# Pre-layernorm windowed attention and ternary feed-forward on one core: GpSimd's copy of the first head's global keys ahead of its weight split, and the last two output tiles sent one by one

## The chip, the core and the metric

One core of a Trainium2 chip runs the whole program in one launch. The metric is the device time of one execution, in microseconds (us); where several executions are given, their median counts. The engines work side by side and meet at semaphores: PE (TensorE, matmuls; PEld is its weight load), DVE (VectorE), ACT (ScalarE), POOL (GpSimd) and SP (SyncE, which here only issues DMAs).

## The reference

```python
def attn(hidden, Wq, Wk, Wv, Wo):            # hidden 1 x 1024 x 256, 16 heads of 128
    q, k, v = (hidden @ W for W in (Wq, Wk, Wv))      # per head: 1024 x 128
    local = abs(q_pos - kv_pos) < 32
    glob = (q_pos < 16) | (kv_pos < 16)               # 16 global positions
    scores = q @ k.T * 128 ** -0.5 + where(local | glob, 0, -inf)
    return concat_heads(softmax(scores) @ v) @ Wo

def ffn(x, w1, b1, w2, b2):                  # w1 1024 x 256, w2 256 x 1024
    # bit_quant(w): w/mean(|w|) rounded and clipped to -1, 0, 1
    return gelu(x @ bit_quant(w1).T + b1) @ bit_quant(w2).T + b2

x = x + attn(layernorm(x), Wq, Wk, Wv, Wo)
x = x + ffn(layernorm(x), w1, b1, w2, b2)
```

## The kernel before

The 1024 rows are eight tiles of 128. Everything that is multiplied is carried as two 16-bit parts, a high one and a low one, so that each product is three matmul passes (`PASSES`). The heads go in eight pairs; within a pair a phase `(p, a)` attends head `a` and, beside that, projects the keys (K0, K1), queries (Q0, Q1) and values (V0, V1) of the next head. Pairs 1 to 5 are a hardware loop, the others are written out. Every engine has its own program, written by hand in order, and waits on semaphores; no scheduler reorders anything.

The keys of a head lie in tiles of 144 columns: 128 own keys and, behind them, a copy of the 16 global keys, so that one matmul scores a tile against both. GpSimd makes these copies (`globalkeys`, one instruction, L411, output `k`): it reads the first 16 keys of tile 0 and writes them behind all eight tiles, high and low part, and then raises `s_kg`. TensorE's `scores` (L1218) of a new head wait for that.

GpSimd also splits the next head's weights into the two parts (`split`): a scaled f32 copy (L427, tile `wsc`), the high part (L428, tile `wsp`) and the low part by subtraction (L431), which raises `s_wsp`. The projection of the next head, block K0 (L1195), waits for `s_wsp`. `globalkeys` is called inside `split`, between the high and the low part.

At the start the first head is projected by hand-placed blocks in the order of `FIRST`: K0, Q0, V0, K1, V1, Q1. Ahead of Q1 stand the first two `scores`:

```python
pe.wait_ge(s_pjlo, 3)      # low parts of K0, Q0, K1 written
pe.wait_ge(s_vlo, 1)       # low part of V0
pe.wait_ge(s_kg, 1)        # global keys copied
scores(0, 0)
scores(0, 1)
project(name, n % 2, 0, 0, PARTS[name[0]])      # Q1 of the first head
```

Then `phase(0, 0)` begins: a small transpose of the row maxima of the next weights (L1303, waits for DVE's `largest`, L742), `scores(0, 2)`, and block K0 of the second head, which waits for `s_wsp` of the first call of `split`, `split(1, 1, None, None)`.

On DVE `least` (L822) takes the minimum of a tile of scores, `low` (L835) writes the low part of the probabilities. SP's `turn` (L343) waits for two tiles' `low` and issues the DMA that transposes their probabilities from `ph` to `pt`; between its turns SP issues the DMAs of neighbouring values (L332, L333) and of the next weights (L312). TensorE's `attend` (L1233) waits for `pt`.

At the end TensorE makes the eight output tiles one after another (`down`, L1514), DVE adds the residual (`final`, L1141, raises `s_fin`), and SP sends the tiles in four DMAs of two tiles, 256 KB each (L381).

Of the kernel before, what the change touches and what calls it, by code (L numbers as in the profile page):

```python
# [33 lines left out]

def build(nc, x_in, wq_in, wk_in, wv_in, wo_in, w1_in, b1_in, w2_in, b2_in, out):
    _, S, D = x_in.shape
    DH = 128
    NH = wq_in.shape[1] // DH
    F = w1_in.shape[0]
    ST, KC, FC = S // P, D // P, F // P  # L40
# [43 lines left out]
    def ended(step):  # L84
        return [name for name, _, end in step if end == PARTS[name[0]]]
# [5 lines left out]
    out_v = out.rearrange("a (t p) d -> (a p) t d", p=P)  # L91
# [3 lines left out]
    with ExitStack() as ctx:  # L95
        def sb(name, shape, dt=F32):
            return ctx.enter_context(nc.sbuf_tensor(name, shape, dt))
# [4 lines left out]
        def sem(name):  # L102
            return ctx.enter_context(nc.semaphore(name))
# [3 lines left out]
        xn = sb("xn", [P, ST, D])  # L107
# [86 lines left out]
        s_out = sem("s_out")  # L194
# [65 lines left out]
        s_fin = sem("s_fin")  # L260
# [17 lines left out]
        def vs(p, a, i):  # L278

            return NV + p * (2 * NV) + a * NV + sum(n[0] == "V" for n in ORDER[a][:i])  # L280
# [5 lines left out]
        def unit(p, a, t):  # L286
            return p * (2 * ST) + a * ST + t
# [19 lines left out]
        @block.sync  # L307
        def _(sp):
            def load(h, a):

                for m in range(3):
                    sp.dma_start(wst[:, a, m, :, :], w_v[m][:, :, bass.ds(h * DH, DH)]).then_inc(s_w[a], 16)  # L312

            for i in range(2):
                sp.dma_start(x_sb[:, i * (ST // 2):(i + 1) * (ST // 2), :],
                             x_v[:, i * (ST // 2):(i + 1) * (ST // 2), :]).then_inc(s_x[i], 16)
            load(1, 1)
            sp.dma_start(wo_st[:, :, :], wo_in.rearrange("(h p) n -> p h n", p=P)).then_inc(s_wo, 16)
            sp.dma_start(b1c[:, :], b1_in.rearrange("(f p) -> p f", p=P), allow_slow_non_contiguous=True).then_inc(s_wo, 16)
            sp.dma_start(b2r[:, :], b2_in.rearrange("(a d) -> a d", a=1).to_broadcast([P, D])).then_inc(s_wo, 16)  # L320

            def globalvalues(a, n):

                sp.wait_ge(s_vlo, n + 1)
                for l in range(2):
                    sp.dma_start(vext[0:NG, a, l, :, :],
                                 v[0:NG, a, l, 0:1, :].to_broadcast([NG, ST, DH])).then_inc(s_vx[a], 16)

            def besidevalues(a, n):

                sp.wait_ge(s_vlo, n)
                sp.dma_start(vext[NG:NG + HALF, a, :, 1:ST, :], v[P - HALF:P, a, :, 0:ST - 1, :]).then_inc(s_vx[a], 16)  # L332
                sp.dma_start(vext[NG + HALF:EXT, a, :, 0:ST - 1, :], v[0:HALF, a, :, 1:ST, :]).then_inc(s_vx[a], 16)  # L333

            def turn(p, a, t):

                n = unit(p, a, t)
                sp.wait_ge(s_lo, n + 4)
                sp.sem_inc(s_due[3], 1)
                if not (p is 0 and a == 0):  # L340
                    sp.wait_ge(s_pv, n - 4)
                    sp.sem_inc(s_due[3], 1)
                sp.dma_start_transpose(pt[:, t:t + 2, :, :].rearrange("p t l (b q) -> p (t l b) q", b=2),  # L343
                                       ph[:, t % 4:t % 4 + 2, :, :].rearrange("p t l k -> p (t l k)")
                                       ).then_inc(s_pt[t // 2], 16)

            def phase(p, a, loads, projects):
                for s in range(ST):
                    if s % 2 == 0:
                        turn(p, a, s)  # L350
                    if p is LAST - 1 and a == 0:
                        sp.dma_start(w1st[:, s, :], w1_in[s * P:(s + 1) * P, :]).then_inc(s_w12[0], 16)
                    if p is LAST - 1 and a == 1:
                        c, n = divmod(s, 4)
                        sp.dma_start(w2st[:, c, n * D:(n + 1) * D],
                                     w2_in[c * P:(c + 1) * P, n * D:(n + 1) * D]).then_inc(s_w12[1], 16)
                    if s == 0:
                        besidevalues(a, vs(p, a, 0))
                    if s == 0 and loads:
                        sp.wait_ge(s_wsp, p * 2 + a + 2)  # L360
                        load(p * 2 + a + 3, 1 - a)
                    if projects and s == 5 + a:
                        globalvalues(1 - a, vs(p, a, 0))

            sp.wait_ge(s_z, 3)
            sp.wait_ge(s_wlo, 2)
            sp.wait_ge(s_wsp, 1)
            load(2, 0)
            globalvalues(0, 0)
            phase(0, 0, True, True)  # L370
            phase(0, 1, True, True)
            with sp.Fori(1, LAST - 1) as p:
                phase(p, 0, True, True)
                phase(p, 1, True, True)
            phase(LAST - 1, 0, True, True)
            phase(LAST - 1, 1, False, True)
            phase(LAST, 0, False, True)
            phase(LAST, 1, False, False)
            for i in range(ST // 2):
                sp.wait_ge(s_fin, 2 * i + 2)  # L380
                sp.dma_start(out_v[:, 2 * i:2 * i + 2, :], xn[:, 2 * i:2 * i + 2, :]).then_inc(s_out, 16)  # L381
            sp.wait_ge(s_out, 16 * (ST // 2))


        @block.gpsimd
        def _(pool):
# [16 lines left out]
            def globalkeys(a, first):  # L403

                if first is None:
                    pool.wait_ge(s_pjlo, 1)
                else:
                    pool.wait_ge(s_klo, first + 1)
                    pool.sem_inc(s_due[1], 1)
                rows = k[:, a, :, 0:ST * KS].rearrange("p l (t c) -> p l t c", c=KS)  # L410
                nc.gpsimd.tensor_copy(rows[:, :, :, P:KS],  # L411
                                      rows[:, :, 0:1, 0:NG].to_broadcast([P, 2, ST, NG])).then_inc(s_kg, 1)

            def split(h, a, projected, first):
                pool.wait_ge(s_inv, h * 5 + 5)
                if projected is None:
                    if h > 0:
                        pool.wait_ge(s_wsp, h)
                else:
                    pool.wait_ge(s_wsp, h)  # L420
                    pool.wait_ge(s_pj, projected)
                pool.sem_inc(s_due[1], 1)
                w = wst[:, a, :, :, :].rearrange("p m c n -> p m (c n)")
                by = rw[:, a, :].rearrange("p (m n) -> p m n", n=1).to_broadcast([P, 3, KC * DH])
                hi = wsp[:, a, 0, :, :, :].rearrange("p m c n -> p m (c n)")
                lo = wsp[:, a, 1, :, :, :].rearrange("p m c n -> p m (c n)")
                nc.gpsimd.tensor_tensor(wsc[:, :, :], w, by, ALU.mult).then_inc(s_wk, 1)  # L427
                nc.gpsimd.tensor_tensor(hi, w, by, ALU.mult).then_inc(s_wk, 1)  # L428
                globalkeys(1 - a, first)
                pool.wait_ge(s_wk, h * 2 + 2)  # L430
                nc.gpsimd.tensor_tensor(lo, wsc[:, :, :], hi, ALU.subtract).then_inc(s_wsp, 1)  # L431

# [71 lines left out]

            firstvalues()
            split(1, 1, None, None)

            def pair(p):
# [3 lines left out]
            def nexthead(h, a, projected, first):  # L512
                rowscales(h, a)
                split(h, a, projected, first)
# [11 lines left out]
            nc.gpsimd.tensor_tensor(woz[:, :], wom[:, :], invv[:, :], ALU.mult).then_inc(s_womx, 1)  # L526
            outputs(LAST - 1, 0, 0)
            split(NH - 1, 1, blk(LAST - 1, 1, 0), ks(LAST - 1, 1, 0))
            outputs(LAST - 1, 0, 1)
            pool.wait_ge(s_womx, NPAIR + 4)  # L530
# [1032 lines left out]
```

## Time and profile before

| what | value |
|---|---|
| median of 3 executions | 354.2 us (353.01 to 356.05) |
| the profiled execution's own time | 354.04 us |
| its span, first to last instruction | 352.3 us |
| busy share of the span: PE, DVE, ACT, POOL | 94%, 81%, 64%, 54% |
| mean granted TensorE clock | 0.99 of full |

The profiled execution lies 0.2 us from the median. 1.7 us of its time lie outside the span. A timeline row gives the start of an instruction in us from the span's start, how long it took, its engine, its line, what it writes and reads, and in brackets how long the engine had been idle before it and what ended that. A matmul's duration contains its way through the array; from one block's start to the next block's start is what it costs.

### The profile page before, as it was taken

Reading aid. Unit: us, or ns where it says so; the run is one execution under the profiler, and the core shown is the slowest. Engines: PE = TensorE matmul, PEld = TensorE weight load, DVE = VectorE, ACT = ScalarE, POOL = GpSimd, SP = SyncE. Lnnn points to the kernel's source line nnn. Section 1 sums busy time; section 2 is a strip of 40 time slices with the busy share of each in tenths; the row PEclk is TensorE's granted clock in tenths of the full one; section 3 lists DMA queues with packets and bytes.
Section 4 is the critical chain, followed back from the end, with each engine's and each line's share of the span. In section 5 each row is a group of like instructions: output and inputs, shape, how many; then the busy total and the mean of one; then the engine's idle time right before and its main releaser. Section 6 shows DMA issues by size and latency. Waiting matters only on the chain. (4 is left out here: it accounts for less than half of the span.)

```text
span 352.3 us, 11607 instructions
## 1 busy us (share of the span) xinstructions
PE 329.6 (94%) x3935; PEld 243.4 (69%) x3935; DVE 283.9 (81%) x920; ACT 225.8 (64%) x605; POOL 188.6 (54%) x227
## 2 busy tenths in 40 slices
PE   7757899999999999999999999999998999999976
PEld 2334568676867857777686786758677889767645
DVE  7974978788888988989889898989897895448582
ACT  1533787787789778878878877787785205242450
POOL 4213648367485846848566683749999902200300
PEclk9996999999999999999999999999999999999999
DMA  8900836475354545536355363855537200000002
GB/s 237 264 16 0 143 82 140 93 134 127 86 132 91 134 111 124 130 69 161 89 132 127 82 160 84 205 146 143 132 80 92 59 2 0 2 2 0 33 7 83
DMA packets 95534, 34.62 MB, mean 98 GB/s; under 512 B 74896, under 2 KB 95504, under 8 KB 95504
## 3 DMA queue, kind: packets, MB, share of 16 engines
q1 hardware_dynamic: 94688, 33.84, 41.3%
q10 hardware_dynamic: 816, 0.39, 0.4%
q8 instruction: 18, 0.29, 0.4%
q14 instruction: 12, 0.10, 0.1%
HBM read 11.67 MB, written 1.05 MB: 36 GB/s over the span
## 5 line engine op out<-in xcount | busy, mean ns | idle before, releaser
L1195 PE MATMUL pj<-xT,wsp 128*128 128x512 f16 x372 | 92.2, 384 | 2.6 <-DVE xT L781 1.8
L1195 PEld LDWEIGHTS pj<-xT,wsp 128*128 128x128 f16 x372 | 33.5, 98 | 34.0 <-issue 3.6
L1202 PE MATMUL pj<-wsp,xT 128*128 128x128 f16 x744 | 46.7, 219 | 0.4 <-DVE v L812 0.3
L1233 PE MATMUL oo<-pt,v 128*128 128x128 f16 (+1 forms) x384 | 42.2, 219 | 3.9 <-DMA pt<-ph 2.2
L1202 PEld LDWEIGHTS pj<-wsp,xT 128*128 128x128 f16 x744 | 42.7, 98 | 0.7 <-DVE v L812 0.5
L1233 PE MATMUL oo<-pt,vext 80*128 80x128 f16 (+1 forms) x384 | 42.3, 218 | 0.0
L494 POOL TENSOR_TENSOR ot<-of,ot 128x496 f32 (+3 forms) x30 | 34.2, 1141 | 7.2 <-POOL ot L491 7.2
L597 ACT ACTIVATE ss<-ss,mn 128x208 f32<-128x208 f32 x64 | 25.9, 405 | 17.9 <-DVE mn L822 17.2
L491 POOL CAST ot<-of 128x496 f32 (+3 forms) x30 | 18.6, 619 | 33.0 <-ACT of L613 33.0
L822 DVE CUSTOM_DVE_ANT_0 ss<-ss,mask,sc 128x208 f32<-128x208 f32 x64 | 27.8, 435 | 8.8 <-PE ss L1218 8.4
L597 ACT ACTIVATE tp<-tp,mn 128x208 f32<-128x208 f32 x64 | 26.2, 409 | 10.4 <-DVE mn L822 9.5
L1218 PEld LDWEIGHTS tp<-k,q 128*128 128x128 f16 x384 | 25.1, 98 | 11.1 <-issue 2.8
L1218 PE MATMUL ss<-k,q 128*128 128x144 f16 (+1 forms) x384 | 28.7, 213 | 3.8 <-POOL k L411 3.8
L1218 PEld LDWEIGHTS ss<-k,q 128*128 128x128 f16 x384 | 23.2, 99 | 10.2 <-issue 6.5
L822 DVE CUSTOM_DVE_ANT_0 tp<-tp,mask,sc 128x208 f32<-128x208 f32 x64 | 27.8, 434 | 2.9 <-PE tp L1218 2.4
L605 ACT ACTIVATE ph<-tp,ri 128x208 f16<-128x208 f32 x64 | 24.2, 432 | 8.2 <-DVE ri L830 7.0
L427 POOL TENSOR_TENSOR wsc<-wst,rw 128x768 f32<-128x768 f32 x15 | 22.0, 1468 | 13.9 <-DVE invv L765 10.6
L1218 PE MATMUL tp<-k,q 128*128 128x144 f16 (+1 forms) x384 | 28.4, 211 | 0.0
L1233 PEld LDWEIGHTS oo<-pt,v 128*128 128x128 f16 x384 | 23.6, 98 | 5.0 <-DMA pt<-ph 2.6
L605 ACT ACTIVATE ph<-ss,ri 128x208 f16<-128x208 f32 x64 | 24.3, 431 | 4.3 <-DVE ri L830 3.1
L471 POOL TENSOR_TENSOR ge<-ge,gri 64x1024 f32<-64x1024 f32 x8 | 15.1, 1887 | 22.2 <-DVE gri L950 22.2
L1233 PEld LDWEIGHTS oo<-pt,vext 80*128 80x128 f16 x384 | 26.8, 98 | 0.0
(182 smaller groups left out, 763.3 us busy)
## 6 DMA issues: line engine op xcount, KB each, us to landing
vext<-v SPq DMA_DIRECT2D x32, 112.0 KB, 2.3
wo_st<-in_L_attn_Wo_dram SPq DMA_DIRECT2D x1, 2048.0 KB, 11.4
wst<-in_L_attn_Wk_dram SPq DMA_DIRECT2D x15, 128.0 KB, 2.3
wst<-in_L_attn_Wq_dram SPq DMA_DIRECT2D x15, 128.0 KB, 2.3
wst<-in_L_attn_Wv_dram SPq DMA_DIRECT2D x15, 128.0 KB, 2.4
x_sb<-_attn_hidden_states_dram SPq DMA_DIRECT2D x2, 512.0 KB, 5.3
vext<-v SPq DMA_DIRECT2D x32, 32.0 KB, 2.1
pt<-ph SPq DMA_TRANSPOSE x64, 2.8
```

The source lines that it names most:

```text
L427: nc.gpsimd.tensor_tensor(wsc[:, :, :], w, by, ALU.mult).then_inc(s_wk, 1)
L471: nc.gpsimd.tensor_tensor(ge[:, :], ge[:, :], by, ALU.mult).then_inc(s_gn, 1)
L491: nc.gpsimd.tensor_copy(o[:, 0, :], of[:, quad, lo:512]).then_inc(s_ohi, 1)
L494: nc.gpsimd.tensor_tensor(o[:, 1, :], of[:, quad, lo:512], o[:, 0, :], ALU.subtract).then_inc(s_olo, 1)
L597: nc.scalar.activation(sq[t % 4][:, 0:KEYS], sq[t % 4][:, 0:KEYS], ACT.Exp, bias=mn[:, b:b + 1], scale=-1.0, accum_out=rs[:, b:b + 1]).the ...
L605: nc.scalar.activation(ph[:, t % 4, 0, 0:KEYS], sq[t % 4][:, 0:KEYS], ACT.Copy, scale=ri[:, t % 2:t % 2 + 1]).then_inc(s_hi, 1)
L822: V.tensor_tensor_reduce(out=sq[t % 4][:, 0:KEYS], in0=sq[t % 4][:, 0:KEYS], in1=mask[:, var(t), :], scale=sc[:, a:a + 1], scalar=3e38, op ...
L1195: last = mm(bk[bank], wsp[:, a, lw, m, c, :], xT[:, c, lx, i * 512:(i + 1) * 512], start=n == 0, stop=n == len(passes) - 1)
L1202: last = mm((bk[bank] if to is None else to)[:, t * P:(t + 1) * P], xT[:, c, lx, (i * 4 + t) * P:(i * 4 + t + 1) * P], wsp[:, a, lw, MV, c ...
L1218: last = mm(sq[t % 4][:, c:c + n], q[:, a, lq, c0:c0 + P], taken(lk), start=i == 0, stop=i == 2)
L1233: last = mm(dst, w, m, start=i == 0, stop=i == 5)
```

## The change

Two things are moved. In the first call of `split` (the only one with `first` being `None`), `globalkeys` is called ahead of all three split instructions instead of between the second and the third; the other 15 calls of `split` stay as they are. And the last two output tiles, 6 and 7, go out in a DMA each of 128 KB as soon as each is written; the other six go in pairs as before.

```diff
-            for i in range(ST // 2):
-                sp.wait_ge(s_fin, 2 * i + 2)
-                sp.dma_start(out_v[:, 2 * i:2 * i + 2, :], xn[:, 2 * i:2 * i + 2, :]).then_inc(s_out, 16)
-            sp.wait_ge(s_out, 16 * (ST // 2))
+            for t, end in ((0, 2), (2, 4), (4, 6), (6, 7), (7, 8)):
+                sp.wait_ge(s_fin, end)
+                sp.dma_start(out_v[:, t:end, :], xn[:, t:end, :]).then_inc(s_out, 16)
+            sp.wait_ge(s_out, 16 * 5)
...
                 pool.sem_inc(s_due[1], 1)
+                if first is None:
+                    globalkeys(0, None)
                 w = wst[:, a, :, :, :].rearrange("p m c n -> p m (c n)")
...
                 nc.gpsimd.tensor_tensor(wsc[:, :, :], w, by, ALU.mult).then_inc(s_wk, 1)
                 nc.gpsimd.tensor_tensor(hi, w, by, ALU.mult).then_inc(s_wk, 1)
-                globalkeys(1 - a, first)
+                if first is not None:
+                    globalkeys(1 - a, first)
                 pool.wait_ge(s_wk, h * 2 + 2)
                 nc.gpsimd.tensor_tensor(lo, wsc[:, :, :], hi, ALU.subtract).then_inc(s_wsp, 1)
```

On GpSimd, at the start of the program, before: the first head's value weights (L462 to L465), then the second head's split with the copy inside it.

```order
L462 TENSOR_TENSOR wsc<-wst,rw 128x256 [waits s_inv,s_mask]
L463 TENSOR_TENSOR wsp<-wst,rw 128x256
L465 TENSOR_TENSOR wsp<-wsc,wsp 128x256 [waits s_wk]
L427 TENSOR_TENSOR wsc<-wst,rw 128x768 [waits s_inv,s_wsp]
L428 TENSOR_TENSOR wsp<-wst,rw 128x768
L411 COPY k<-k 128x2x8x16 [waits s_pjlo]
L431 TENSOR_TENSOR wsp<-wsc,wsp 128x768 [waits s_wk]
L399 TENSOR_SCALAR rw<-rinv 128x2 [waits s_inv]
```

The same place now; the lines behind L411 have moved down by two or three (L427, L428 and L431 are L429, L430 and L434):

```order
L465 TENSOR_TENSOR wsc<-wst,rw 128x256 [waits s_inv,s_mask]
L466 TENSOR_TENSOR wsp<-wst,rw 128x256
L468 TENSOR_TENSOR wsp<-wsc,wsp 128x256 [waits s_wk]
L411 COPY k<-k 128x2x8x16 [waits s_inv,s_wsp,s_pjlo]
L429 TENSOR_TENSOR wsc<-wst,rw 128x768
L430 TENSOR_TENSOR wsp<-wst,rw 128x768
L434 TENSOR_TENSOR wsp<-wsc,wsp 128x768 [waits s_wk]
L399 TENSOR_SCALAR rw<-rinv 128x2 [waits s_inv]
```

The copy has passed the first two instructions of the split and stands behind the split's own waits; the subtraction now follows directly on the instruction whose result it waits for (`s_wk`).

On TensorE nothing moves. What waits there, in both kernels: the values V1 (L1202), the first `scores`, Q1, the transpose of the maxima, `scores(0, 2)`, and block K0 of the second head (waits for `s_wsp`).

```order
L1202 MATMUL pj<-wsp,xT 128x128 x23
L1218 MATMUL ss<-k,q 128x144 [waits s_vlo,s_kg,s_pjlo]
L1218 MATMUL ss<-k,q 128x144 x2
L1218 MATMUL ss<-k,q 128x64 x3
L1218 MATMUL ss<-k,q 128x144 x3
L1218 MATMUL ss<-k,q 128x64 x3
L1195 MATMUL pj<-xT,wsp 128x512 x6
L1303 MATMUL tp<-identf,am 3x128 [waits s_am,s_lo]
L1218 MATMUL tp<-k,q 128x144 x3
L1218 MATMUL tp<-k,q 128x64 x3
L1195 MATMUL pj<-xT,wsp 128x512 [waits s_wsp,s_vlo]
L1195 MATMUL pj<-xT,wsp 128x512 x5
```

The copy that moved on GpSimd raises `s_kg` for the second row here, the split raises `s_wsp` for the last but one.

## Rows read from the trace of the kernel before

**Rows 1.** Waits of TensorE: who for whom, us in total, times, longest.

```profile
PE ss L1218 <- POOL k L411: 3.8, 1, 3.8
```

**Rows 2.** Timeline, 23 to 35 us, of PE, DVE and POOL.

```profile
23.00 1.51 PE L1202 MATMUL pj<-wsp,xT 128*128 128x128 f16 x24
...
24.63 0.14 DVE L765 COPY invv<-inv 128x1 f32<-128x1 f32 x1
24.98 1.47 POOL L427 TENSOR_TENSOR wsc<-wst,rw 128x768 f32<-128x768 f32 x1 [10.57 <-DVE invv L765]
...
26.41 1.47 POOL L428 TENSOR_TENSOR wsp<-wst,rw 128x768 f16<-128x768 f32 x1
27.82 0.40 POOL L411 COPY k<-k 128x256 f16<-128x256 f16 x1
28.18 1.64 POOL L431 TENSOR_TENSOR wsp<-wsc,wsp 128x768 f16<-128x768 f32 x1
...
28.36 1.20 PE L1218 MATMUL ss<-k,q 128*128 128x144 f16 x12 [3.85 <-POOL k L411]
...
29.37 2.75 PE L1195 MATMUL pj<-xT,wsp 128*128 128x512 f16 x6
...
30.11 0.95 DVE L742 TENSOR_REDUCE am<-wst 128x3 f32<-128x768 f32 x1
...
32.13 0.73 PE L1218 MATMUL tp<-k,q 128*128 128x144 f16 x6
...
32.66 1.87 PE L1195 MATMUL pj<-xT,wsp 128*128 128x512 f16 x6
...
34.11 0.75 DVE L835 SCALAR_TENSOR_TENSOR ph<-ss,ri,ph 128x208 f16<-128x208 f32 x2
...
34.37 0.44 PE L1218 MATMUL tp<-k,q 128*128 128x144 f16 x6
```

**Rows 3.** Stretches: length, busy us per engine, granted clock, DMA share, GB/s.

```profile
20.00:21.00 1.00, 0.00 (x0) 0.00 (x0) 1.00 (x3) 0.00 (x0) 0.00 (x0) 1.00 0.00 0
...
26.50:27.50 1.00, 0.00 (x0) 0.00 (x0) 0.00 (x0) 0.00 (x0) 1.00 (x1) 0.59 0.00 0
...
28.50:33.50 5.00, 5.00 (x27) 2.72 (x26) 2.40 (x10) 2.19 (x7) 1.32 (x1) 0.50 0.00 0
33.50:44.30 10.80, 9.34 (x102) 5.80 (x100) 10.28 (x39) 7.72 (x22) 5.47 (x7) 1.00 0.75 124
```

**Rows 4.** Waits of GpSimd: the mean is the total over the times.

```profile
POOL ot L494 <- POOL ot L491: 7.2, 30, 0.3
```

**Rows 5.** Timeline of PE, 36 to 45 us.

```profile
36.43 1.46 PE L1195 MATMUL pj<-xT,wsp 128*128 128x512 f16 x6
37.72 0.44 PE L1218 MATMUL ss<-k,q 128*128 128x144 f16 x6
...
44.33 0.34 PE L1233 MATMUL oo<-pt,v 128*128 128x128 f16 x3 [1.45 <-DMA pt<-ph]
```

**Rows 6.** Timeline, 34 to 43 us: SP's DMA issues, and DVE's `low`.

```profile
34.97 1.34 SPq L343 DMA_TRANSPOSE pt<-ph  x1
...
37.78 0.77 DVE L835 SCALAR_TENSOR_TENSOR ph<-tp,ri,ph 128x208 f16<-128x208 f32 x2
...
38.81 0.47 SPq L312 DMA_DIRECT2D wst<-in_L_attn_Wv_dram  x1
...
39.40 3.66 SPq L343 DMA_TRANSPOSE pt<-ph  x2
```

**Rows 7.** DMA issues of the whole run: times, KB, median us to landing.

```profile
pt<-ph SPq DMA_TRANSPOSE x64, 2.8
```

**Rows 8.** A stretch in the loop over pairs, columns as in rows 3.

```profile
124.00:164.00 40.00, 40.00 (x528) 29.08 (x527) 34.96 (x125) 32.76 (x94) 25.67 (x32) 1.00 0.51 123
```

**Rows 9.** Timeline, 349 to 353 us: the last issue of SP.

```profile
349.71 0.37 SPq L381 DMA_DIRECT2D out_dram<-xn  x1
```

**Rows 10.** A stretch behind that issue, columns as in rows 3.

```profile
350.75:351.00 0.25, 0.00 (x0) 0.00 (x0) 0.00 (x0) 0.00 (x0) 0.00 (x0) 1.00 1.00 344
```

## The prediction

> **What bounds the kernel now.** I read the waits of TensorE first. Nearly all of the run it has work: in a stretch of 40 us inside the loop it is busy for 40.00 us, at the full clock [rows 8]. Its one long wait is 3.8 us, once, for GpSimd's copy of the global keys [rows 1]. So the question is what stands in that wait, and whether time gained so early stays gained.
>
> The timeline of the start shows the place. TensorE ends the values V1 at 24.51 (23.00 + 1.51) and stands still until the first scores begin at 28.36. GpSimd gets its last scale at 24.77 and starts at 24.98 with the scaled copy, then the high part, and only at 27.82 the 0.40 us of copying that TensorE waits for [rows 2]. The copy's own input has long been there: the low parts of K0, Q0 and K1 stand ahead of the scale (L765) in DVE's program. Only the place in GpSimd's queue holds it back.
>
> The stretches show a second cost. The granted clock is 1.00 (2.4 GHz) up to the wait, falls inside it, is 0.50 (1.2 GHz) from 28.5 to 33.5, when TensorE works without a break, and is back at 1.00 behind that [rows 3].
>
> **The copy goes first.** It can start at 24.98 in place of 27.82, so 2.84 us earlier. From its start to the first scores are 0.54 us (27.82 to 28.36) [rows 2], so these begin at about 25.5, after 1.0 us of standing still. A whole microsecond without a matmul, 20 to 21, left the clock at 1.00 [rows 3], so I take the full clock here.
>
> The split gets later, but little. The copy costs 0.36 us of GpSimd (27.82 to 28.18) wherever it stands, and the two instructions behind it begin 1.43 us apart (24.98 to 26.41) [rows 2]. So the scaled copy starts at 25.34, the high part at 26.77 and ends at 28.24. What is lost is a cover: the subtraction waits for the high part's completion, and before the copy filled that time. The nearest row, GpSimd waiting for its own last instruction, has 7.2 us in 30 waits, 0.24 each [rows 4]; below, nothing is lost. I take 0.2: the subtraction runs from 28.4 to 30.1, 0.25 later than before.
>
> That makes the split the next wait of TensorE. From 25.5 on, at the full clock, it does the 12 scores, Q1, one transpose, `scores(0, 2)`. The transpose waits for DVE's maximum, which began 1.75 us after the first scores and took 0.95 [rows 2]: ready by 28.2 at the latest. A block of scores costs 0.28 and a projection 1.29 (36.43 to 37.72) [rows 5], so TensorE has done all this by 28.6. Block K0 of the second head needs the whole split; it began at 32.66, and now begins at 30.1 and 0.1 for the semaphore, 30.2. It then takes 1.29, where in part it ran at the half clock before (32.66 to 34.37). So the scores behind it start at 31.5 in place of 34.37: **2.9 us earlier**. Of the 3.8 us of the wait, some 1.0 stays ahead of the scores and some 1.6 comes back as a wait for the split.
>
> **What is late next.** From 34.37 to 42.9 TensorE ran on its own work, and DVE and ACT follow it, so this moves as one by 2.9. At 42.88 (44.33 - 1.45) it stood still for 1.45 us for the transposed probabilities of tiles 2 and 3 [rows 5]. SP had issued that DMA at 39.40, 4.9 us ahead, while the median lands in 2.8 [rows 6, 7]. SP came late to it: its first `turn` was at 34.97, right behind `low` (34.11 + 0.75 [rows 2]), then neighbouring values and weights until 39.28, though the `low` for the second turn had ended at 38.55 [rows 6]. Now the first `low` follows `scores(0, 2)`, which moves by 4.0 us (32.13 to 28.1, behind the maximum), so SP is free by 35.3; the second pair's `low` moves with TensorE to 35.6, and the issue to 35.7, 3.7 us earlier. TensorE wants the data at 42.88 - 2.9 = 40.0. If it again lands 4.9 after the issue, it is there at 40.6 and the wait is 0.7; if it lands in 2.8, there is none. So of 1.45 us between 0.75 and 1.45 go; I take **1.1**, the middle, since one row is as near as the other.
>
> Behind that every engine is chained to the others and to DMAs issued in program order, and TensorE has no slack in the loop that would eat the gain [rows 8]. I let it stand to the end.
>
> **The last two tiles.** The last DMA is issued at 349.71 and moves 256 KB at 344 GB/s [rows 9, 10], 0.76 us. Now half of it is behind the last tile: **0.37** less. Tile 6 goes out one tile, 1.75 us, before and is no longer on the engines by then. SP's extra issue of 0.37 lies in that gap, and nothing is queued behind it but the last wait. Bounds: 0.0, if only a fixed time counts, and 0.38, as that is half of what moved; the row is nearest to the upper end.
>
> The Trainium skill (DMA: Bandwidth & Descriptors, Measured and Rules for kernel authors) speaks for large transfers and against small ones; it has 64 KB at 0.95 us and 1 MB at 6.15. A straight line between them gives, as an estimate, 1.99 for 256 KB and 1.30 for 128: the end would gain 0.7, and the sum be 4.7. That two halves take longer than the whole costs nothing here, since only one is waited for; the trace has the whole at 0.76 us, well under that line.
>
> **Sum.** 2.9 + 1.1 + 0.37 = 4.4 us of the profiled execution's 354.04: 349.6. The median lies 0.2 above it, so **349.8**. With the bounds (2.9 + 0.75 + 0.0 to 3.1, no cover lost, + 1.45 + 0.38) this case reaches from 349.3 to 350.6.
>
> **The rivals.**
>
> *The clock falls again.* The new order leaves TensorE with two shorter pauses, 1.0 us before the scores and 1.6 before K0, with only some 2 us of matmuls at full clock between 25.5 and 28.6. In the trace the clock fell about 2 us after TensorE had stopped and came back about 5.1 us after it had begun again (28.36 to 33.5) [rows 2, 3]. If it falls in the second pause, K0 and what follows run at half for such a stretch: 5.1 us of work at half cost 2.6, so the gain is 1.8 and the time 352.4; with a shorter stretch some 351.5. For it: little work lies around that pause. Against it: neither pause is as long as the 3.85 us one, and 1 us without any work left the clock alone. The Trainium skill (TensorE: Matmul & The Clock Gate, What's actually happening) has it that the gate goes by how busy TensorE has been recently; the trace agrees, with 0.50 behind the long wait; by that rule two pauses close together are worse than either alone.
>
> *The transfers keep their time.* If the probabilities landed at 44.3 for a reason that does not move with the chain, TensorE would wait there for all that it had gained, and only the end's 0.37 would be left: 353.8. For it: 2.1 of the 4.9 us to landing aren't explained by SP. Against it: the issue waits for `low`, which moves.
>
> *Slower.* It is the clock once more, if it stays low for long. The gain of 4.4 us is eaten when 8.8 us of TensorE's work run at half, 1.7 times what the trace shows; at twice the trace's 5.1 (10.2 us) the time is 354.2 - 4.4 + 5.1 = 354.9, and at three times 357.5. Nothing in the trace has such a stretch, since TensorE has no further pause of this size behind 44.3.
>
> **How the numbers follow.** The forecast case gets 0.68, the falling clock 0.19, the fixed transfers 0.07, the slower case 0.06. A measurement of this kernel can tell about 1% (3.5 us) from no change, since its executions differ by 3 us; 350.7 is the border. Of the forecast's 0.68, 0.59 lie under it and 0.09 behind. Faster 0.59; within 1% 0.09 + 0.19 + 0.07 + 0.02 of the slower case = 0.37; slower 0.04. The range takes in the forecast with 0.4 us to either side for the spread between executions, and the falling clock: 348.9 to 352.6.
>
> **What would show it.** Right: the copy is GpSimd's first instruction at about 25 us and the scores follow half a microsecond behind; TensorE's long wait for GpSimd is gone, and a wait of 1 to 2 us for the split stands ahead of K0 at about 30.2; the clock is 1.00 through 25 to 35; the wait for `pt` is under 0.8 us; the loop begins some 4 us earlier; the last DMA is busy for 0.4 us. Wrong: a stretch at 0.50 behind 28 us, a wait for `pt` of its old length or a new one later, or an equal loop entered earlier that ends at the old time.

## The result, and the profile after

The changed kernel takes 349.72 us (median of 6 executions, 349.05 to 350.61) beside 354.28 us of the kernel before (6 executions, 351.85 to 356.05): ratio 0.987, interval 0.984 to 0.990. Run again later beside other kernels (e0 below) it took 351.35 beside 354.24: ratio 0.990, interval 0.987 to 0.993. So it is faster, by 1.3% and 1.0% in the two comparisons; their intervals overlap, and the second suggests that part of the first one's 4.6 us was luck. Two executions below, 421.82 us of e4 and 550.61 of a kernel before, ran at mean clocks of 0.754 and 0.56 and stand in no ratio. The profiled execution below took 349.69 us, its span is 347.9 us; 4.4 us less span than before.

TensorE's waits in the changed kernel, columns as in [rows 1]:

```profile
PE pj L1198 <- POOL wsp L434: 1.5, 1, 1.5
...
PE ss L1221 <- POOL k L411: 1.0, 1, 1.0
```

The 3.8 us for the copy have become 1.0 us for the copy and 1.5 us for the split, one after the other. The timeline shows both, and answers to [rows 2] and [rows 5]; lines of the kernel behind L411 have moved by two or three:

```profile
25.00 0.14 DVE L768 COPY invv<-inv 128x1 f32<-128x1 f32 x1
25.35 0.40 POOL L411 COPY k<-k 128x256 f16<-128x256 f16 x1 [10.91 <-DVE invv L768]
...
25.90 0.71 PE L1221 MATMUL ss<-k,q 128*128 128x144 f16 x12 [1.01 <-POOL k L411]
...
28.54 0.44 PE L1221 MATMUL tp<-k,q 128*128 128x144 f16 x6
28.69 1.64 POOL L434 TENSOR_TENSOR wsp<-wsc,wsp 128x768 f16<-128x768 f32 x1
...
30.47 1.46 PE L1198 MATMUL pj<-xT,wsp 128*128 128x512 f16 x6 [1.49 <-POOL wsp L434]
...
31.77 0.44 PE L1221 MATMUL tp<-k,q 128*128 128x144 f16 x6
...
36.04 4.22 SPq L343 DMA_TRANSPOSE pt<-ph  x2
...
40.05 0.33 PE L1236 MATMUL oo<-pt,v 128*128 128x128 f16 x3
```

The scores start 0.55 us behind the copy. All of this is 0.37 us late (25.00 for 24.63, the last scale) because this execution had its low clock early, ahead of anything that the change touches (e6 below, the same up to its last DMAs, has no low clock and that scale at 24.64); from 15 us on the clock is full, in the pauses too. Stretches, columns as in [rows 3]:

```profile
12.00:13.00 1.00, 1.00 (x5) 1.00 (x6) 0.92 (x9) 0.67 (x2) 0.55 (x1) 0.50 1.09 349
...
15.00:16.00 1.00, 1.00 (x6) 0.48 (x5) 1.00 (x4) 0.99 (x2) 0.00 (x0) 0.98 0.23 47
```

```profile
29.00:30.00 1.00, 0.00 (x0) 0.00 (x0) 0.98 (x4) 0.50 (x2) 1.00 (x1) 1.00 0.00 0
```

The first attention on tiles 2 and 3, for which TensorE stood still at 42.9 before, comes at 40.05 with no wait; that is 4.28 us earlier than before, though the scores at 31.77 are only 2.60 earlier (34.37). Between these two points 1.68 us more were gained: the wait of 1.45 us, and 0.23 on the way to it. The wait is gone because the transposing DMA, issued at 36.04 here and at 39.40 in the kernel before, landed sooner behind its issue; after 4.9 us TensorE would still have waited 0.9. First here, then before:

```profile
DMA to landing us min/median/max: 2.9/2.9/2.9
```

```profile
DMA to landing us min/median/max: 4.9/4.9/4.9
```

The last DMA is issued at 345.76, 3.95 us earlier than in [rows 9], and the span ends 2.11 us behind it in place of 2.55:

```profile
345.76 0.34 SPq L381 DMA_DIRECT2D out_dram<-xn  x1
```

### The profile page after: what moved, and what is told of

Same layout as the page of the kernel before. It is cut to its first block and busy times, and to the rows that moved or that the text cites. A ratio compares the mean times of both kernels' runs of the same rounds, so it can differ in the third digit from the quotient of the medians.

```text
span 347.9 us, 11608 instructions
## 1 busy us (share of the span) xinstructions
PE 327.6 (94%) x3935; PEld 243.1 (70%) x3935; DVE 283.8 (82%) x920; ACT 225.9 (65%) x605; POOL 188.8 (54%) x227
## 5 line engine op out<-in xcount | busy, mean ns | idle before, releaser
L1198 PE MATMUL pj<-xT,wsp 128*128 128x512 f16 x372 | 90.5, 379 | 4.2 <-DVE xT L784 1.8
L838 DVE SCALAR_TENSOR_TENSOR ph<-tp,ri,ph 128x208 f16<-128x208 f32 x64 | 24.5, 423 | 0.5 <-ACT ph L608 0.5
```

Source lines behind the costliest of these rows:

```text
L838: V.scalar_tensor_tensor(ph[:, t % 4, 1, 0:KEYS], sq[t % 4][:, 0:KEYS], ri[:, t % 2:t % 2 + 1], ph[:, t % 4, 0, 0:KEYS], ALU.mult, ALU.sub ...
L1198: last = mm(bk[bank], wsp[:, a, lw, m, c, :], xT[:, c, lx, i * 512:(i + 1) * 512], start=n == 0, stop=n == len(passes) - 1)
```

## The experiments

Two theories were tested. The first is the prediction's: the gain is the copy's place, bounded next by the split and by the second transposing DMA, plus half a last transfer. The second is that TensorE's clock makes the difference. Times are medians; "K0" is the second head's first projection, "tiles 2, 3" the attention that waited at 44.33 before (a start time, from the profiled execution).

| kernel | K0 | tiles 2, 3 | median us (executions) | before beside it | ratio, interval |
|---|---|---|---|---|---|
| before | 32.66 | 44.33 | | | |
| changed | 30.47 | 40.05 | 349.72 (6) | 354.28 | 0.987, 0.984 to 0.990 |
| e0 changed, again | 31.48 | 43.24 | 351.35 (6) | 354.24 | 0.990, 0.987 to 0.993 |
| e1 copy only | 30.19 | 41.73 | 352.64 (10) | 354.6 | 0.994, 0.991 to 0.997 |
| e2 output only | 32.72 | 43.89 | 354.06 (10) | 354.32 | 0.998, 0.996 to 1.000 |
| e3 copy second | 30.82 | 42.29 | 351.81 (4) | 354.6 | 0.993, 0.990 to 0.995 |
| e4 before, wait filled | 31.73 | 43.09 | 354.19 (9) | 354.6 | 1.000, 0.997 to 1.002 |
| e5 split in two | 29.15 | 40.36 | 350.71 (4) | 354.6 | 0.990, 0.986 to 0.993 |
| e6 changed, last four tiles in one | 30.11 | 39.69 | 350.26 (1) | 354.32 | |
| e7 before, turn first | 32.70 | 43.48 | 355.56 (10) | 354.24 | 1.003, 1.000 to 1.006 |
| e8 split in two, turn first | 29.21 | 38.95 | 352.18 (10) | 354.24 | 0.995, 0.992 to 0.997 |
| e9 changed, pauses filled | 30.23 | 40.10 | 350.27 (6) | 354.24 | 0.989, 0.986 to 0.992 |
| e10 GpSimd issues weights | 29.15 | 40.47 | 351.11 (6) | 354.32 | 0.990, 0.987 to 0.994 |
| e11 the same, filled | 28.65 | 41.92 | 353.03 (12) | 354.32 | 0.996, 0.993 to 0.998 |

**e1, the copy alone.** The changed kernel with the output in four pairs again:

```diff
-            for t, end in ((0, 2), (2, 4), (4, 6), (6, 7), (7, 8)):
-                sp.wait_ge(s_fin, end)
...
+            for i in range(ST // 2):
+                sp.wait_ge(s_fin, 2 * i + 2)
```

> The copy first, the output in four pairs as before. Theory: the copy's place is worth all but the end, so the second head's K0 starts about 2.2 us earlier than before, the wait for the transposed probabilities of tiles 2 and 3 (1.5 us) is gone, the last DMA takes 2.6 us from issue to the end as before; about 350.2 us, 1.1% faster than before. Rival, the two output DMAs carry more than their size says: 351 or more.

K0 came 2.5 us earlier than before (2.2 expected), but the time is 352.64, not 350.2. The profiled execution (352.22 us) shows the falling clock, the prediction's first rival, at work; stretches of it:

```profile
25.00:31.00 6.00, 3.36 (x29) 1.93 (x30) 4.46 (x15) 2.83 (x10) 4.90 (x4) 1.00 0.00 0
31.10:34.50 3.40, 3.40 (x14) 1.49 (x13) 1.32 (x5) 1.12 (x3) 0.00 (x0) 0.50 0.59 135
```

TensorE had its two pauses between 25 and 31, the clock fell to half just behind them, and the work from 31.1 to 34.5, behind the start of K0, ran at half: tiles 2 and 3 at 41.73, 1.68 us later than in the changed kernel's profile, although K0 was 0.28 earlier. Over the ten executions the time follows the mean clock of each: 349.55 at 1.000, 351.06 to 352.22 at 0.995, 352.45 to 353.94 at 0.990. So the median tells above all how often and where the clock fell. The number of this run's own rival (351 or more, for the two output DMAs) came out too, but not for its reason: e2, which has those DMAs alone, gains 0.26 us, and by its interval no more than 1.3.

**e0, the changed kernel again**, to see whether it scatters in the same way.

> The changed kernel itself, on the chip and beside the runs of the kernels sent with it. Theory: its gain depends on where TensorE's clock falls once in the first 35 us; the copy alone had single times from 349.6 (clock 1.000 over the run) over 351 to 352 (0.995) to 352.5 to 354 (0.990). If the output DMAs count for their 0.4 us only, the changed kernel has the same scatter here, median 351 to 352.5. Rival, the two short DMAs at the end are worth 2 us and more: median 349.7 again, whatever the clock.

It does: 349.75 to 352.68, median 351.35. The execution profiled here took 352.68; its clock fell twice, the second time behind the pauses:

```profile
22.00:25.00 3.00, 3.00 (x13) 1.30 (x12) 0.20 (x2) 0.60 (x1) 0.00 (x0) 0.50 0.11 27
25.00:31.00 6.00, 3.73 (x45) 2.51 (x43) 4.51 (x17) 2.92 (x9) 4.56 (x4) 1.00 0.00 0
...
32.00:35.00 3.00, 3.00 (x13) 1.41 (x12) 0.43 (x4) 0.60 (x1) 0.00 (x0) 0.50 0.46 105
```

So of four profiled executions with the copy in first place and no other change ahead of 45 us (changed, e0, e1, e6) two have the fall behind the pauses and two don't. By their times (349.05 to 350.61) the first comparison's six executions were of the better kind; a profile shows it for one of them.

**e9, the pauses filled.** Matmuls that nobody reads, 4 ahead of the first scores, 2 ahead of the transpose, 6 ahead of K0:

```diff
+            def fill(n):
+                for _ in range(n):
+                    mm(oo[0][:, :], wsp[:, 0, 0, MK, 0, :], xT[:, 0, 0, 0:512], start=True, stop=True)
```

> The changed kernel with 4, 2 and 6 matmuls that nobody reads in TensorE's three pauses before K0 of the second head. Theory of the falling clock: with no pause left the clock has no reason to fall behind 25 us; no run has a mean clock under 0.995, and the median is 1 to 2.5 us under that of the changed kernel on the same chip. Rival, the clock doesn't decide here: same median within 0.7 us.

350.27 beside 351.35: 1.1 us, at the lower edge of what was expected, and no execution under 0.995 (three at 1.000, against one of six in e0). The intervals of the two ratios overlap, so that it beats the changed kernel is likely and not shown. In the profile the pauses are closed but for 0.36 us ahead of K0, and the clock stays up:

```profile
26.00:31.00 5.00, 4.62 (x32) 2.09 (x30) 3.77 (x15) 2.60 (x9) 4.01 (x3) 1.00 0.00 0
```

**e4, the wait of the kernel before filled**, to price the clock without the copy's place:

```diff
+                    zeros(0, 16)
                     pe.wait_ge(s_kg, 1)
```

> The kernel before with 16 matmuls that nobody reads in TensorE's long wait for the copy, so that the clock has no reason to fall. Theory, clock and place both cost: the scores still start at about 28.4, K0 ends some 1.7 us earlier than before, and 1.2 to 3.2 us of the whole are gained: 351.0 to 353.0. Rival, the clock is the whole cost: as fast as the copy alone, about 350.2. Rival, the place alone: 354, no change, although the clock is at 1.00 through 28 to 34.

The clock stayed up through the wait and behind it, and that was worth nothing that can be measured: 354.19 beside 354.6, ratio 1.000. Stretches:

```profile
24.00:29.00 5.00, 4.76 (x39) 2.56 (x37) 1.80 (x7) 0.71 (x2) 3.50 (x4) 1.00 0.06 13
29.00:34.00 5.00, 4.46 (x41) 2.45 (x39) 3.81 (x15) 3.20 (x10) 1.34 (x1) 1.00 0.00 0
```

In the profiled execution (353.23 us; its clock was low from 13 to 15, its last scale 0.52 late) K0 came 0.93 earlier and tiles 2 and 3 1.24, but these still waited 1.2 us for the transposed probabilities. By the medians the theory's 1.2 to 3.2 us were too much, and the last rival held: the place makes the difference. e9 beside e4 says the same, since both have their waits filled: 0.989, 0.44 us of it from the output, beside 1.000. So a low clock ahead of a wait that comes anyway cost no more than 1 us here (by e4's interval); behind it, in e1, it cost 1.7.

**e3, the copy in second place**, behind the scaled copy of the weights:

```diff
-                if first is None:
-                    globalkeys(0, None)
...
                 nc.gpsimd.tensor_tensor(wsc[:, :, :], w, by, ALU.mult).then_inc(s_wk, 1)
+                if first is None:
+                    globalkeys(0, None)
```

> As the changed kernel, but the copy stands behind the scaled copy of the weights, so 1.4 us later. Theory, the split bounds K0: the first scores start 1.4 us later, K0 starts where it does in the changed kernel (within 0.3 us), time within 0.4 us of it, about 349.8. Rival, the gain is the copy's own advance: K0 starts 1.4 us later, 351.1. Rival, the clock: a pause of 2.4 us makes it fall, 351 to 352, with a stretch at 0.50 behind 27 us.

Its timeline has the first scores 1.15 us later than the changed kernel and K0 0.35 later; counted from the last scale (24.75 here, 25.00 there) it is 1.40 and 0.60. Its clock was at half from 27 to 30:

```profile
27.05 1.20 PE L1221 MATMUL ss<-k,q 128*128 128x144 f16 x12 [2.42 <-POOL k L411]
...
30.54 0.44 PE L1221 MATMUL tp<-k,q 128*128 128x144 f16 x6
30.82 1.46 PE L1198 MATMUL pj<-xT,wsp 128*128 128x512 f16 x6
```

So K0 does not follow the copy one for one, but the split doesn't bound it either: that ended at 30.05, and TensorE came to K0 only at 30.82, from work at half clock. The rival that held is the clock's, with its stretch at 0.50 and 351.81 between 351 and 352. One wait shows where the time went:

```profile
PE oo L1236 <- DMA pt<-ph: 1.3, 1, 1.3
```

`scores(0, 2)` were 2.0 us later (30.54 for 28.54), 1.15 of it from the first scores and 0.85 from the work in between; with them the first `low`, SP's first turn (33.10 for 31.10) and, behind the weights, the second (37.54 for 36.04), and that DMA took 4.7 us to land. What the second place costs at full clock this run doesn't tell.

**e5, the split in two.** Keys and queries are split first, values behind them under a semaphore of their own, on which V0 and the next load wait:

```diff
-            split(1, 1, None, None)
+            pool.wait_ge(s_inv, 10)
+            globalkeys(0, None)
...
+            for m0, m1, done, base, last in ((0, 2, s_wk, 4, s_wsp), (2, 3, s_wv, 2, s_wv)):
...
+                nc.gpsimd.tensor_tensor(wsc[:, m0:m1, :], w1v[:, m0:m1, :], by, ALU.mult).then_inc(done, 1)
+                nc.gpsimd.tensor_tensor(hi, w1v[:, m0:m1, :], by, ALU.mult).then_inc(done, 1)
+                pool.wait_ge(done, base)
+                nc.gpsimd.tensor_tensor(lo, wsc[:, m0:m1, :], hi, ALU.subtract).then_inc(last, 1)
```

> As the changed kernel, but the first split does keys and queries first and values behind them, with a semaphore of their own, so that K0 waits for two thirds of the split. Theory, K0's wait for the split (1.5 us) is the next bound: K0 starts 1.4 to 1.6 us earlier than in the changed kernel and most of that stays: 348.2 to 348.7. Rival, SP is late next: its second transposing DMA can't be issued before it has issued the next weights, so TensorE waits 0.5 to 1.5 us for the probabilities of tiles 2 and 3 and the time is 349.2 to 349.7.

The rival held in its mechanism; the time, 350.71, lies above its 349.2 to 349.7. K0 waits 0.16 us and starts 1.32 earlier, and tiles 2 and 3 wait for it all:

```profile
29.15 1.46 PE L1214 MATMUL pj<-xT,wsp 128*128 128x512 f16 x6 [0.16 <-POOL wsp L524]
...
40.36 0.34 PE L1252 MATMUL oo<-pt,v 128*128 128x128 f16 x3 [1.32 <-DMA pt<-ph]
```

SP issued at 35.54, when it was through with the weights, and the landing took 4.8 us.

**Why the landing takes 2.9 or 4.8 us.** About that time a packet of 16 KB stands on the instruction queue (q8). In the profile of the kernel before it starts at 41.09, 1.69 us behind the issue at 39.40, while the transposing DMA's packets move; the DMA queues from 41.0 to 41.2, packets, MB, share of 16 engines:

```profile
q1 hardware_dynamic: 211, 0.05, 119.5%
q8 instruction: 1, 0.02, 47.1%
```

In the changed kernel it starts at 38.40, 2.36 us behind the issue, when they are through (38.3 to 38.5):

```profile
q8 instruction: 1, 0.02, 30.1%
q1 hardware_dynamic: 3, 0.00, 1.1%
```

In all 14 profiles the landing goes with that distance. Where the packet came 1.25 to 2.24 us behind the issue (before, e0, e1, e2, e3, e4, e5, e7, e9), the DMA landed 4.2 to 4.9 us behind it; where it came 2.36 us behind or later (changed, e6, e8, e10, e11), in 2.7 to 3.5. The margin is narrow: the changed kernel itself has 2.36 and 2.9 in the first profile, 2.24 and 4.5 in e0.

What the packet does shows where it came just in time. In e9 it starts at 38.03, 2.23 us behind the issue, and takes 0.97 us, to 39.00. From 1.0 to 2.6 us behind the issue SP's queue moved 1056 packets in the changed kernel and 1054 in e9; between 38.10 and 38.95 e9 moved none, and the last two started as the 16 KB packet ended. In order: changed, 37.04 to 38.64; e9, 36.80 to 38.40; e9, 38.95 to 39.10:

```profile
q1 hardware_dynamic: 1056, 0.26, 72.6%
```

```profile
q1 hardware_dynamic: 1054, 0.26, 72.6%
...
q1 hardware_dynamic: 2, 0.00, 1.9%
```

The DMA landed 1.1 us behind these two, 4.3 behind its issue. e0 and e1 have the same 1054 and the same two at the end of their 16 KB packets. So the packet holds up what is left of the transposing DMA, though the trace doesn't name the DMA engine that a packet runs on.

The packet follows TensorE: 6.5 to 7.0 us behind the scores at 34.37 of the kernel before, or the same scores, in ten profiles, and 7.3 to 8.2 in the four (e0, e1, e10, e11) where TensorE ran at half clock or stood still for 1.7 us and more in between. Two kernels moved SP's issue against it.

**e7 and e8, the second turn ahead of the weights**, in the kernel before and in e5:

```diff
+                    if early and s == 2:
+                        sp.wait_ge(s_wsp, 2)
+                        load(3, 1)
...
-                    if s == 0 and loads:
+                    if s == 0 and loads and not early:
```

> The kernel before with SP's next weights behind the second transposing DMA in the first phase. Theory: it is issued at 38.7 in place of 39.4, so 2.4 us ahead of the instruction packet at 41.1, lands 2.9 us later, and TensorE's wait of 1.5 us goes without the copy being moved: 352.6. Rival, SP's lateness was not the cause: landing 4.9 after the issue, wait 0.7, 353.4; or the gain is given back within the loop: 354.2.

> The split in two parts, and in the first phase SP issues the next weights behind its second transposing DMA in place of ahead of it. In the runs so far that DMA landed 2.9 us after its issue where the 16 KB packet on the instruction queue came 2.4 us behind the issue, and 4.6 to 4.9 us where it came 1.2 to 1.7 behind. Theory, the two collide: the issue is now at about 34.7, the packet at 37.0, so it lands by 37.7, TensorE doesn't wait, and tiles 2 and 3 are attended 1.3 us earlier than in the changed kernel; 348.4 where the clock doesn't fall late. Rival, the landing is slow for the traffic of the weights and neighbours around it: lands after 38.9, no gain against the changed kernel.

In e8 the issue is at 34.78, the packet 2.37 us behind, the landing takes 2.8, and tiles 2 and 3 come at 38.95, the earliest of all, with the traffic around it the same but for the weights. In e7 the issue came at 38.94, only 2.21 us ahead of the packet, and the landing took 4.5. So the distance to the packet decides in both, as the theory of a collision has it, and not the traffic of the weights, which stood behind the issue in both. Neither gained: e7 is no faster than the kernel before (the lower end of its interval is 1.000), and e8 is likely slower than e5. The waits of e8 behind 38 us:

```profile
PE pj L1217 <- DVE gmn L815: 1.7, 1, 1.7
PE oo L1255 <- DMA vext<-v: 1.1, 1, 1.1
```

DVE's `largest` stood 2.11 us for the later weights (0.4 in e5), and the reduction that TensorE wants (`gmn`) stands behind it in DVE's program; no run took that chain away alone.

**e10 and e11, the next weights issued by GpSimd**, so that neither is late; e11 with 4 and 2 filling matmuls:

```diff
+            for m in range(3):
+                nc.gpsimd.dma_start(wst[:, 1, m, :, :], w_v[m][:, :, 3 * DH:4 * DH]).then_inc(s_w3, 16)
```

> The split in two parts, and the next weights of the first phase are issued by GpSimd, which is idle there, in place of SP. So SP is free for its second transposing DMA as soon as the probabilities are written, at about 34.8, and the weights come no later. Theory: the instruction packet at 37.0 is 2.2 us behind the issue, so nearly all of that DMA has landed; tiles 2 and 3 are attended at 38.8 to 39.0, 1.1 us earlier than in the changed kernel, and no new wait takes it back: 349.5 to 350.5 with the clock's scatter, against 351.3 of the changed kernel. Rival: it lands 4.6 us or more behind the issue, or another wait comes, and the time is that of the changed kernel.

> The same with 4 and 2 matmuls that nobody reads in TensorE's two pauses. Theory: with the clock kept up as well, no run has a mean clock under 0.995 and the median is 348.7 to 349.8, the fastest of all. Rival, the clock doesn't decide: same as without them.

e10's landing took 3.0, but TensorE's first attention, which also needs the neighbouring values, came at 37.09 in place of 35.49 in e5: the two DMAs of these values landed 3.7 us behind their issues in place of 2.2, and the weights now move beside them. 351.11, the time of the changed kernel beside e0. e11 is slower (353.03) and fell to 0.990 in four of twelve executions, against its theory; its profile has a wait at the same place, with the clock at half behind it:

```profile
PE oo L1255 <- DMA vext<-v: 2.1, 1, 2.1
```

So no kernel here is shown to beat the changed one.

**e2 and e6, the end.** e2 is the kernel before with the new output loop; e6 the changed kernel with the last four tiles in one DMA:

```diff
-            for t, end in ((0, 2), (2, 4), (4, 6), (6, 7), (7, 8)):
+            for t, end in ((0, 2), (2, 4), (4, 8)):
```

> The kernel before with the last two tiles sent one by one. Theory: from the last issue to the end 2.11 us in place of 2.55, so 0.44 faster, which times of single executions can't tell from no change: 353.8 beside 354.3. Rival, the two short DMAs are worth 2 us: 352.3.

> The changed kernel with the last four tiles in one DMA of 512 KB. Theory, the moving of the bytes counts: from the last issue to the end 0.76 us more than with 256 KB, 3.3 us. Rival, a fixed time counts: 2.5 us.

e2's 354.06 beside 354.32 can't be told from no change, as expected. The profiles can: from the last issue to the end of the span it takes 2.10 to 2.12 us with 128 KB (changed, e0, e2, e3, e5, e8 to e11), 2.54 to 2.55 with 256 KB (before, e1, e4, e7) and 3.33 with 512 KB (345.14 to 348.47 in e6). The bytes count.

## Why the prediction was right, and where its steps were off

The time (349.8 forecast, 349.72 and 351.35 measured), the sign and the range held. The first hit is closer than the steps deserve: between the two profiled executions (4.39 us of span, 4.37 forecast) misses of -0.30, +0.58, -0.33 and +0.07 us cancel. The terms:

- The copy goes first: right. The scores follow it by 0.55 (forecast 0.54), the subtraction starts 3.34 us behind the copy's start (forecast 3.4), K0 waits for the split by 1.5 (forecast 1.6). The scores behind K0 are 2.60 us earlier, forecast 2.9; the difference is the early low clock, 0.37, which has nothing to do with the change (2.96 in e6, without it).
- What is late next: mis-sized. The wait for the probabilities and the way to it gave 1.68 us, forecast 1.1 between 0.75 and 1.45. The middle was taken without knowing what made the landing 4.9 us; the runs showed that it was the instruction packet, and that the issue had by luck moved just far enough from it (2.36 us; at 2.24, in e0, the same kernel's DMA took 4.5 and TensorE waited 0.34). I had one row for each end and no cause.
- "I let it stand to the end": off by 0.33. 4.28 us at tiles 2 and 3 are 3.95 at the last issue. The way between them took 305.38 us before and 305.71 here, and 305.35 to 307.25 in e0 to e4, e6 and e9, where that part of the program is the same but for the output; so 0.33 is within the scatter of single executions.
- The last two tiles: 0.44 in place of 0.37, in nine profiles alike. The line through the Trainium skill's sizes (DMA: Bandwidth & Descriptors, Measured), 0.7, was further off; those sizes are of loads that GpSimd issues, this is a store that SP issues, and the measurement decides.

The step that missed is the chance of the falling clock, 0.19. It happened in two of four profiles, and where it did (e1, e0), tiles 2 and 3 came at 41.73 and 43.24 in place of 39.69 and 40.05, and the times were 352.22 and 352.68, near the 351.5 to 352.4 that this rival was given; e1 is without the new output, and e0's clock had fallen once before. The reason that I gave against it (the pauses are shorter than the old one, and a microsecond without work had left the clock alone) looked at each pause by itself; e9, which closed them, had no execution of six under 0.995, e0 had two of six. The Trainium skill's rule (TensorE: Matmul & The Clock Gate, What's actually happening), that the gate goes by how busy TensorE has been recently, fits e0 and e1, though the same pauses left the clock at 1.00 in the changed kernel and e6; it deserved more weight than the one row of 20 to 21 us.

The two comparisons differ by as much. In 62 executions of the kernel before the time follows the mean clock (medians): 352.16 at 1.000 (one), 353.24 at 0.995 (seven), 354.28 at 0.990 (42), 355.33 at 0.985 (ten), and 356.27 and 356.88 at 0.981. The changed kernel's twelve are at 1.000 (two), 0.995 (eight) and 0.990 (two). At 0.995 both have several, 353.24 and 349.9: 3.4 us at like mean clock, so part of the 4.6 is likely the clock of those executions. But the mean tells how long the clock was low and not where: the changed kernel's eight at 0.995 reach from 349.05 to 352.21. That the close hit of the forecast owes something to this is plain.

The other rivals: the transfers did not keep their time (the issue moved, and so did the landing), and nothing was slower.

## What to carry to other kernels

An instruction that another engine waits for belongs ahead of the work it needn't wait for; but price it at the next two waits behind it, since e4 and e5 moved K0 by 0.9 and 3.5 us against the kernel before, and tiles 2 and 3 then waited for one DMA's landing. A row that lands late (4.9 for a median of 2.8) is a question and not a bound: find what collides with it before you take the middle. Where executions scatter with the clock, look at how long it was low and where, and repeat the comparison, before a gain near 1% is called measured.

## What the runs showed of the hardware

- The second transposing DMA of SP landed in 2.7 to 3.5 us, or in 4.2 to 4.9 when a 16 KB packet of the instruction queue started 1.25 to 2.24 us behind its issue (14 profiles). In e0, e1 and e9 two of its 1056 packets were left, stood until that packet had ended, and cost 1.3 to 1.6 us against the changed kernel's 2.9.
- TensorE's granted clock fell to 0.50 at different places in executions of the same kernel: 12 to 15 us in one of the changed kernel, 22 to 25 and 32 to 35 in another. Low from 31.1 to 34.5, behind the start of K0, it cost 1.7 us at tiles 2 and 3 (e1); kept up through the long wait and behind it, it gave no measurable time (e4).
- Halving a 256 KB output DMA took 0.44 us off its way from issue to the end of the span (nine profiles), doubling it added 0.78 (one).
